# Windowed attention: the order of transposes and weighted values on TensorE, by single units and by pairs

**Profile.** One profiled execution on the slowest core, in us unless ns is written; L12 is line 12 of the kernel. 1 busy time (PEld: TensorE's weight loads), 2 busy tenths in 40 slices (PEclk: granted clock), 3 DMA queues, 4 the chain that ended last, 5 costly groups with the idle time before them and its releaser, 6 DMA issues. The chain is left out here.

```text
span 2116.1 us, 33052 instructions
## 1 busy us (share of the span) xinstructions
PE 1808.2 (85%) x10178; PEld 941.6 (44%) x10296; DVE 1263.9 (60%) x2781; ACT 1122.7 (53%) x2440; POOL 564.1 (27%) x799
## 2 busy tenths in 40 slices
PE   1659999869999998999989989999899999857886
PEld 1544444325445444354453544535445354324555
DVE  5435354255765757557566576665765656337986
ACT  2723343346555565555655556556555565326674
POOL 0425665512413224132231321412313123200000
PEclk9779999979999999999999999999999999968998
DMA  3631212141120210202212221020110200030110
GB/s 90 173 111 51 77 59 86 61 87 30 32 53 6 59 40 20 59 0 59 52 39 50 73 50 40 20 59 16 43 40 20 59 20 20 1 103 25 64 41 30
DMA packets 74765, 106.82 MB, mean 50 GB/s; under 512 B 8528, under 2 KB 50384, under 8 KB 74448
## 3 DMA queue, kind: packets, MB, share of 16 engines
q1 hardware_dynamic: 74704, 106.08, 19.5%
HBM read 57.59 MB, written 14.90 MB: 34 GB/s over the span
## 5 line engine op out<-in xcount | busy, mean ns | idle before, releaser
L1866 POOL TENSOR_SCALAR norm_work<-norm_work,inv_sums 128x256 f32<-128x256 f32 x512 | 239.9, 482 | 329.1 <-DVE inv_sums L1594 329.1
L1875 POOL TENSOR_TENSOR wide<-hidden,wide 128x512 bf16<-128x512 f32 x96 | 113.9, 1193 | 643.4 <-ACT wide L1804 643.4
L1766 ACT ACTIVATE norm_work<-masked_ahead,neg_top 128x256 f32<-128x256 f32 x352 | 174.8, 498 | 113.8 <-DVE neg_top L1586 112.5
L94 PE MATMUL banks<-oT,layer_parts 128*128 128x512 bf16 (+1 forms) x495 | 189.7, 383 | 35.7 <-DVE hidden L1656 30.1
L1327 PE MATMUL banks<-ident,norm_work 128*128 128x128 f32 x1024 | 168.9, 288 | 48.1 <-POOL norm_work L1866 28.1
L95 PE MATMUL banks<-oT,layer_parts 128*128 128x512 bf16 (+1 forms) x497 | 189.4, 381 | 13.6 <-DVE hidden L1656 11.9
L96 PE MATMUL banks<-oT,layer_parts 128*128 128x512 bf16 (+1 forms) x497 | 189.4, 381 | 0.8
L1586 DVE CUSTOM_DVE_ANT_0 masked_ahead<-banks,mask 128x256 f32<-128x256 f32 x340 | 128.2, 418 | 67.0 <-PE banks L1310 58.6
L1343 PE MATMUL banks<-wide,V 128*64 128x128 f32 x2048 | 166.6, 287 | 0.0
L1310 PE MATMUL banks<-kT,q_hat 64*128 64x256 f32 x1024 | 156.1, 415 | 6.2 <-DVE kT L1538 6.2
L1327 PEld LDWEIGHTS banks<-ident,norm_work 128*128 128x128 f32 x1024 | 110.4, 142 | 113.3 <-POOL norm_work L1866 75.9
(11 more groups left out here) (325 smaller groups left out, 3829.7 us busy)
## 6 DMA issues: line engine op xcount, KB each, us to landing
halves_swapped<-raw SPq DMA_DIRECT2D x256, 128.0 KB, 2.3
rope<-in_rope SPq DMA_DIRECT2D x64, 256.0 KB, 5.0
whole_layer<-in_weights SPq DMA_DIRECT2D x16, 523.0 KB, 5.7
next_layer<-apart SPq DMA_DIRECT2D x16, 261.5 KB, 4.4
tk_x<-in_x SPq DMA_DIRECT2D x8, 512.0 KB, 5.0
hankel<-lags SPq DMA_DIRECT2D x8, 512.0 KB, 6.2
layer_parts<-lags SPq DMA_DIRECT2D x8, 512.0 KB, 7.0
gate_branch<-ACC SPq DMA_DIRECT2D x8, 512.0 KB, 3.2
```

The source lines that it names most:

```text
L94: nc.tensor.matmul(out, w(HI), x(HI), start=start, stop=False)
L1766: f(probs[:, u % (DEEP + 1), e, :], masked(u, e), ACT.Exp, scale=-1.0, bias=neg_top[:, u % DEEP, e:e + 1], accum_out=sums[:, w, h:h + 1]). ...
L1866: g.tensor_scalar(probs[:, u % (DEEP + 1), e, :], probs[:, u % (DEEP + 1), e, :], inv_sums[:, w, 2 * p + e:2 * p + e + 1], 1.0, ALU.mult, ...
L1875: g.tensor_tensor(hh[0:rows, LO, j, :], hidden[0:rows, j % 2, :], hh[0:rows, HI, j, :], ALU.subtract)\
```

**Timings so far.**

| what | value |
|---|---|
| time, median of 3 runs | 2115.6 us (2111.72 to 2119.14) |
| the profiled execution's own time | 2117.89 us |
| its span | 2116.1 us, mean granted TensorE clock 0.954 |
| PE (TensorE matmul) busy | 1808.2 us, 85% |
| PEld (TensorE weight load) busy | 941.6 us, 44% |
| DVE (VectorE) busy | 1263.9 us, 60% |
| ACT (ScalarE) busy | 1122.7 us, 53% |
| POOL (GpSimd) busy | 564.1 us, 27% |

**Reference program.**

```python
def local_attention(q, k, v):
    b, h, n, d = q.shape
    w = n // WINDOW                                   # WINDOW = 128, 8 heads of 64
    bq = q.reshape(b, h, w, WINDOW, d) * QK_SCALE
    bk = k.reshape(b, h, w, WINDOW, d)
    bv = v.reshape(b, h, w, WINDOW, d)
    ...
    bk, bv = (look_around(bk), look_around(bv))       # the window before and this one: 256 keys
    sim = jnp.einsum('bhwid,bhwjd->bhwij', bq, bk)
    mask = (i < j) | (i > j + WINDOW) | (j == -1)
    sim = jnp.where(mask, -jnp.finfo(sim.dtype).max, sim)
    attn = jax.nn.softmax(sim, axis=-1)
    out = jnp.einsum('bhwij,bhwjd->bhwid', attn, bv)
    return out.reshape(b, h, n, d)

def _layer(x, wqkv, qs, ksc, wo, lg, lb, w1, b1, w2, b2):
    ...
    x = x + o @ wo
    ...
    h = a * jax.nn.gelu(g, approximate=False)
    x = x + h @ w2 + b2
    return x
```

**Patch.** It alters only the order in which TensorE issues the work of the attention of a turn. Before, each step has one unit's transposes and one unit's weighted values, with the scores of two units at every other step. After, each step d has the scores of two units, the transposes of units 2d-2 and 2d-1, and the weighted values of 2d-4 and 2d-3. The values of the next turn's first two windows (`values`) move with the last steps. The orders of the other engines, the buffers and the banks stay.

```diff
-                for u in range(UNITS + 5):
-                    if EARLY <= u < UNITS and u % 2 == 0:
-                        scores(n, u // 2)
-                    if 3 <= u < UNITS + 3:
-                        turn_probs(u - 3)
-                    if u >= 5:
-                        weigh_values(u - 5)
-
-                    if next_made is not None and u in (UNITS + 1, UNITS + 3):
+                last = UNITS // 2
+                for d in range(EARLY // 2 - 1, last + 2):
+                    if EARLY // 2 <= d < last:
+                        scores(n, d)
+                    if d == last and next_made is not None:
                         now(pe, s_masked, n)
-                        values(next_made, (u - UNITS) // 2)
+                        values(next_made, 0)
+                    if d <= last:
+                        for u in (2 * d - 2, 2 * d - 1):
+                            turn_probs(u)
+                    if d == last + 1 and next_made is not None:
+                        values(next_made, 1)
+                    if d >= EARLY // 2:
+                        for u in (2 * d - 4, 2 * d - 3):
+                            weigh_values(u)
```

**Outcome.** The edit cost 14.0% of the run time.

The changed kernel takes 2412.43 us (median of 4 runs, 2412.13 to 2412.99), against 2116.52 us before on the same chip: ratio 1.1401, 95% interval 1.138 to 1.1422. It is 296 us slower.

A forecast was written before the change was run, and what follows sets the result against it. The prediction took TensorE to bound the windowed attention, with a closed loop lengthening each pair. It summed 2116 + 200 for the loop + 40 for the clock, less a little for slack, to 2345 us, range 2265 to 2425.

The forecast's parts named there:

- the direction: Whole kernel: slower with chance 0.92, faster 0.05, within 0.3% 0.03.
- the forecast of 2345: Whole kernel: predicted time 2345 us, range 2265 to 2425.
- TensorE bounds the attention: Windowed attention before the change: two units repeat every 3.42 us on TensorE without an idle time.
- The ring: Attention pairs: scores, mask, softmax, copy, then turn and weighings take 5.50 us instead of 3.42; 96 x 2.08 = 200 us.
- the start of the stage, taken for slack: Attention stage's start: slack there, with the stage's tail, was to take a little off the sum.
- The copy closes the ring: Attention: the turn of 2d-1 needs bank 5 emptied by ScalarE's copy of 2d-3, which follows the softmax of 2d.
- A fifth to a third of the attention at 1.2 GHz: TensorE's clock in attention: idling about 2.3 us a pair lowers it for that share, adding some 40 us.
- The grouping is worth 0.17 us a pair: Turns and weighings on TensorE: grouping alike saves an estimated 0.17 us a pair.
- The 22 us: Attention, other side: if copy and probabilities were ready, only grouping remains, 128 pairs x 0.17 = 22 us, giving 2094 us.

**Why the prediction was right: a ring through three engines, and a clock that costs three times what was set down.**

The main cause: the change issues the transposes of unit 2d-1 right behind the scores of step d instead of behind those of step d+1. They need a bank that ScalarE empties only after the softmax of 2d, and that softmax needs the scores TensorE has just made. TensorE therefore waits 2.25 us in each steady pair of units, and this recurring idle time brings its clock down besides. Put back to the old place, with the grouping by pairs kept, the kernel took 2113.78 us, a ratio of 0.9999 to the kernel before; with the new place and no grouping it took 2311.05 us.

The path and the direction came out as forecast. The time, 67 us above the forecast of 2345 but inside its range, did so with one term far too small and two errors in the rest that nearly cancelled. Point by point:

1. *TensorE bounds the attention: 3.42 us a pair, without an idle time.* Right for the pair that was read, not for the turn. A turn of the kernel before at full clock has two longer pairs, of 4.72 and 4.66 us: TensorE waits 1.09 and 0.67 us for GpSimd's normalising in the first and 1.21 us for ScalarE's copy in the third. Its five intervals from scores to scores average 3.93 us. The line of the last of these waits:

```profile
829.59 0.63 PE L1327 MATMUL banks<-ident,norm_work 128*128 128x128 f32 x4 [1.21 <-ACT wide L1773]
```

2. *The ring takes 5.50 us a pair, against 3.42, six times a turn in 16 turns: 200 us.* Right in each member: scores to mask 1.36 us, mask to softmax 0.89, softmax to the end of the copy 1.57, the same as in the trace before. Left out was the 0.15 us from the copy's end to the transposes; the transposes and values behind it took 0.56 and 1.03 instead of 0.59 and 1.09. Together 5.56 us where the clock is full. The multiplication was too simple: the pairs it replaces were not all of 3.42 us, and the start of the stage, taken for slack, grew too. The changed kernel with four useless matmuls added in each wait shows the ring without the slow clock in one of its turns. Here are a turn at full clock of the kernel before, and that turn (stretch, length, busy us of the engines, and third from the end the granted clock):

```profile
818.52:849.96 31.44, 27.82 (x253) 18.69 (x254) 21.67 (x86) 20.00 (x67) 14.05 (x30) 1.00 0.00 0
669.28:711.77 42.49, 38.22 (x300) 27.33 (x302) 21.84 (x86) 20.06 (x67) 13.96 (x30) 1.00 0.00 0
```

   The turn is 11.05 us longer: 8.1 in the five intervals from scores to scores, 2.8 before the first scores (they stand 3.39 us behind the first transposes instead of 0.59, as they now come after the transposes of unit 1), and 0.1 behind the last. Over 16 turns that is 177 us, an estimate.

3. *The copy closes the ring, not the probabilities.* Right. With the copy put ahead of the softmax on ScalarE the wait fell to 1.68 us and GpSimd's normalising ended it; the kernel took 2284.6 us.

4. *A fifth to a third of the attention at 1.2 GHz adds some 40 us.* This is the term that was mis-sized. Of the 298.5 us that the stages grew, 177 belong to the order alone, so about 121 came with the clock. A second reading agrees: inside the stages TensorE was busy 558.5 us in the changed kernel and 432.9 us with the same grouping at the old place, 126 us less. The four useless matmuls in each wait gave back 86 us net, with the ring as long as before: 2326.69 us instead of 2412.43. They did not give back all, as 127 us of the stages in their profiled execution were still at the lower level. Both factors of the term were too low. The attention stages spent 308 of 798.3 us at the lower level, 39%, and each such microsecond cost about 0.4 us, since the lower level falls on the groups that follow the waits and hardly on the waits. Those groups are on the ring: scores at half speed (2.08 us, not 1.14) delay the mask, and so everything behind them. The Trainium skill, TensorE: Matmul & The Clock Gate, section "Part 1: The HAM clock gate", says that the slow clock is the default and that recent activity of the array releases it; the trace agrees, with a mean granted clock of 0.807 in attention with the waits and 0.980 without.

5. *The grouping is worth 0.17 us a pair and would give 2094 us if nothing waited.* The saving is real and larger at the best place in a turn, 3.11 us a pair instead of 3.42. The 22 us are not: with pairs at the old place the time is unchanged, and TensorE waits 1.46 us for ScalarE's copy in another pair of the same turn, where it had waited 1.21. ScalarE's own work there is about 2.5 us a pair (four exponentials at a pitch of 0.50 us, and 0.48 for the copy), 2.9 with the copy of finished output, and it too stood idle up to 0.57 us. Which fixed order takes the saving back was not separated.

The sum: about 177 us for the order and 121 for the clock, where 200, less a little, and 40 were set down. That the first came out near its forecast is partly luck: too much for the pairs, too little for the start. How the 121 us split over the places of a turn was not measured apart.

**What to carry to other kernels.**

Before an instruction is moved forward in the queue of the engine that bounds a stage, follow what it waits for back through the fixed orders of the other engines: if the chain arrives at something this same engine issues just ahead of the new place, the software pipeline has lost a stage, and the length of the ring replaces the engine's own time. Read a whole turn and not one steady pair for the baseline: here the pair of 3.42 us stood for an average of 3.93. Add a term for TensorE's clock to each wait that recurs, and count it on the ring, since slow matmuls in front of the wait lengthen it. A saving inside the bounding engine is worth only what its waits for the others leave: here one group of pairs went from 3.42 to 3.11 us and the kernel stayed at 2114 us.

**What the runs showed of the hardware.**

Matmuls added in an idle time of TensorE can pay: four a pair, with a result that nobody reads, took 86 us off. The time that the stages spent at the lower clock level fell from 308 to 127 us. With a wait of 1.68 us in a pair of 5.01 the stage had a granted clock of 1.00 in three of 16 turns and down to 0.81 in others (116 us at the lower level), while with 2.25 in 5.56 us it was 0.78 to 0.83 in every turn.

Matmuls of one shape differ by what stands beside them. The scores (64x128 by 64x256, two heads on the two halves of the rows) take 1.07 us for eight rows of the trace, 0.13 us each; the added ones, all on the same half, took 3.22 us for 14 rows when seven matmuls were added to each wait, 0.23 each. The Trainium skill, TensorE: Matmul & The Clock Gate, section "Part 3: Packing small matmuls — row/col tiling", says that tiles of the array with different positions compute concurrently, and the two figures agree with it.
